# Joined routing and expert blocks with stationary weights in the downward products

### Which function is being tuned?

```
xn = layer_norm(x)
top2, weight = route(xn @ gate_w)           # 2 of 8 experts for each token
for e in range(8):                          # only the tokens that chose e
    h = gelu(xn_e @ W1[e] + b1[e])          # [slots, 256] @ [256, 1024]
    y_e = h @ W2[e] + b2[e]                 # [slots, 1024] @ [1024, 256]
x = x + weight_0 * y(choice 0) + weight_1 * y(choice 1)
```

### What does the change do?

The routing block and the expert block become one, without the barrier. The slots of expert block 0 no longer come back from HBM: VectorE makes a 0/1 matrix for each of 8 tiles of tokens by comparing slot numbers, and 16 products of TensorE with the normalized tokens give the turned rows. The scatter goes on for the other blocks. In the downward product 128 x 128 pieces of `W2` are now stationary and all slots of the block move; the result comes out with the width on the partitions, VectorE copies it to `Y_TURNED`, and TensorE turns it back (`turn_back`) within the next block's upward product. The downward product of a block now follows its own upward product and the turn of the next rows. The middle layer has 18 blocks of 192 slots. The fetches of the weights are split by use, the bias of `W2` has a fetch of its own, and the parameters of later layers are loaded in six cuts beside the first six expert blocks. The side work follows the first result of the experts. The functions that are only moved are left out of the diff below.

```diff
@@ -24,7 +24,7 @@
 HB = HID // P
 STATE, KSIZE, CHUNK = 64, 5, 16
 EXPERT_ROW = 2 * DC * HID + HB + D
-FREE_BLOCK = 2 * P
+FREE_BLOCK = 192
 FREE_BLOCKS = (2 * TOKENS + EXPERTS * (FREE_BLOCK - 1)) // FREE_BLOCK
 SLOTS = FREE_BLOCKS * FREE_BLOCK
 CLEARING = SLOTS // TILES
...
-    RANKS, COUNTS = PS[:, 2048:2176], PS[:, 2560:2688]
+    RANKS, COUNTS, NAMES = PS[:, 2048:2176], PS[:, 2560:2688], PS[:, 3072:3200]
     LOGITS = PS[:, 3584:3584 + TILES * EXPERTS]
-    DOWN = [PS[:, 3072:3072 + D], PS[:, 3584:3584 + D]]
+    DOWN = [PS[:, 3072:3584], PS[:, 3584:4096]]
     ident = K["ident"]
...
+        Y_TURNED = [work(size), work(size)]
+        SLOT_NAMES, ONE_HOT = HT[0][:, 0, :], [HT[1][:, t, :] for t in range(TILES)]
...
+        def fetch_down(sp, n, expert):
+
+            rows = stacked(layer + "_experts", expert)
+            w = WEIGHTS[n % 2]
+            sp.dma_start(w[:, 2048:4096], rows[:, 2048:4096]).then_inc(S(f"w2 {n % 2}"), 16)
+
+        def fetch_bias(sp, n, expert):
+
+            sp.dma_start(B2[n % 2], stacked(layer + "_experts", expert)[:, 4096 + HB:EXPERT_ROW]).then_inc(S(f"b2 {n % 2}"), 16)
+
...
+        def first_weights(sp, expert):
+
+            rows, w = stacked(layer + "_experts", expert), WEIGHTS[0]
+            for at, to in ((0, 2048), (4096, 4096 + HB)):
+                sp.dma_start(w[:, at:to], rows[:, at:to]).then_inc(S("first up"), 16)
+            for at, to in ((2048, 4096), (4096 + HB, EXPERT_ROW)):
+                sp.dma_start(w[:, at:to], rows[:, at:to]).then_inc(S("first down"), 16)
+
...
                 sp.dma_start(GATE_W[:], dram[layer + "_gate_w"]).then_inc(S("gate_w"), 16)
+                if not capacity:
+                    sp.wait_ge(S("slots"), 1)
+                first_weights(sp, expert_of(sp, 0))
                 side.load(aside)
+                sp.wait_ge(S("y zero"), 1)
+                for u, (at, m) in enumerate(parts):
+                    sp.dma_start(slots_out[at:at + m, :], Y[1][0:m, u, :]).then_inc(S("zeros stored"), 16)
+                expert = expert_of(sp, 1)
+                fetch_up(sp, 1, expert)
+                fetch_down(sp, 1, expert)
+                fetch_bias(sp, 1, expert)
                 sp.wait_ge(SCATTERED, 16 * 2 * TILES * turn)
+                fetch_rows(sp, 1)
+                for n in range(blocks):
+                    if n + 2 < blocks:
+                        expert = expert_of(sp, n + 2)
+                        if n:
+                            sp.wait_ge(S("slots turned"), n)
+                        fetch_rows(sp, n + 2)
+                        sp.wait_ge(S("gelu"), (n + 1) * HB)
+                        fetch_up(sp, n + 2, expert)
+                    if n + 2 < blocks:
+                        sp.wait_ge(S("down"), DC * (n + 1))
+                        fetch_down(sp, n + 2, expert)
+                    sp.wait_ge(S("y"), (n + 1) * n_parts)
+                    if n + 2 < blocks:
+                        fetch_bias(sp, n + 2, expert)
+                    for u, (at, m) in enumerate(parts):
+                        sp.dma_start(slots_out[(n + 1) * size + at:(n + 1) * size + at + m, :], Y[n % 2][0:m, u, :])\
+                            .then_inc(S(f"y stored {n % 2}"), 16)
+                    for name, at, params in next_params:
+                        share = -(-width(params) // 6)
+                        if n < 6:
+                            cut = slice(n * share, min((n + 1) * share, width(params)))
+                            sp.dma_start(PARAM[:, at + cut.start:at + cut.stop], dram[name][:, cut]).then_inc(PARAMS_LOADED, 16)
+                    if n == 0 and layer == "l2f":
+                        whole = width(PARAMS_C[:5])
+                        sp.dma_start(PARAM[:, 0:whole], dram["params_c"][:, 0:whole]).then_inc(PARAMS_LOADED, 16)
+                        for half_ in range(2):
+                            sp.dma_start(PARAM[64 * half_:64 * half_ + 64, whole:width(PARAMS_C)],
+                                         dram["params_c"][0:64, whole:width(PARAMS_C)]).then_inc(PARAMS_LOADED, 16)
+                sp.wait_ge(S("y stored 0"), 16 * n_parts * ((blocks + 1) // 2))
+                sp.wait_ge(S("y stored 1"), 16 * n_parts * (blocks // 2))
+                sp.wait_ge(S("zeros stored"), 16 * n_parts)
...
-                side.sizes_tensor(pe)
-                pe.wait_ge(S("rows"), 16 * len(parts))
-                turn_slots(ROWS[0])
+                nc.tensor.matmul(NAMES, K["ones"], K["tri"], start=True, stop=True).then_inc(S("names"), 1)
+                for t in range(TILES):
+                    pe.wait_ge(S("one hot"), t + 1)
+                    for q in range(DC):
+                        last = nc.tensor.matmul(TURNED[q][:, 0:size], XN_ALL[:, t, q * P:(q + 1) * P], ONE_HOT[t],
+                                                start=(t == 0), stop=(t == TILES - 1))
+                last.then_inc(S("first turned"), 1)
+
+                def up(n):
+                    if n:
+                        pe.wait_ge(S(f"w1 {n % 2}"), 32 * loads(n))
+                        pe.wait_ge(S("slots here"), DC * n)
+                    else:
+                        pe.wait_ge(S("first up"), 32)
+                        pe.wait_ge(S("first slots"), DC)
+                    for j in range(HB):
+                        k = n * HB + j
+                        if k >= 4:
+                            pe.wait_ge(S("gelu"), k - 3)
+                        product(PS[:, k % 4 * 512:k % 4 * 512 + size], lambda q: W1[n % 2][:, q, j * P:(j + 1) * P],
+                                lambda q: SLOTS_T[n % 2][:, q, :], DC).then_inc(S("up"), 1)
+                        if n and j == 1:
+                            turn_back(n - 1)
+                        if n == 1 and j == 5:
+                            pe.wait_ge(S("y"), n_parts)
+                            side.sizes_tensor(pe)
+                    if n and n + 1 < blocks:
+                        turn_rows(n + 1)
+
+                def turn_rows(n):
+                    pe.wait_ge(S(f"rows {n % 2}"), 16 * n_parts * loads(n))
+                    turn_slots(ROWS[n % 2])
+
+                def down(n):
+                    if n:
+                        pe.wait_ge(S(f"w2 {n % 2}"), 16 * loads(n))
+                        pe.wait_ge(S("y"), n * n_parts)
+                    else:
+                        pe.wait_ge(S("first down"), 32)
+                    pe.wait_ge(S("gelu"), (n + 1) * HB)
+                    for i in range(DC):
+                        product(DOWN[i][:, 0:size], lambda q: W2[n % 2][:, q, i * P:(i + 1) * P], lambda q: HT[n % 2][:, q, :], HB)\
+                            .then_inc(S("down"), 1)
+
+                def turn_back(n):
+                    for u, (at, m) in enumerate(parts):
+                        if u < 2:
+                            pe.wait_ge(S("down kept"), DC * (n + 1))
+                        else:
+                            pe.wait_ge(S("y"), n * n_parts + u - 1)
+                        for i in range(DC):
+                            last = nc.tensor.transpose(DOWN[u % 2][0:m, i * P:(i + 1) * P], Y_TURNED[i][:, at:at + m], ident)
+                        last.then_inc(S("down turned"), 1)
+
+                up(0)
+                down(0)
+                turn_rows(1)
+                for n in range(1, blocks):
+                    up(n)
+                    down(n)
+                turn_back(blocks - 1)
...
+                for n in range(blocks):
+                    if n:
+                        act.wait_ge(S(f"w1 {n % 2}"), 32 * loads(n))
+                    else:
+                        act.wait_ge(S("first up"), 32)
+                    if n >= 2:
+                        act.wait_ge(S("down"), (n - 1) * DC)
+                    for j in range(HB):
+                        k = n * HB + j
+                        act.wait_ge(S("up"), k + 1)
+                        nc.scalar.activation(HT[n % 2][:, j, :], PS[:, k % 4 * 512:k % 4 * 512 + size],
+                                             ACT.Gelu, bias=B1[n % 2][:, j:j + 1]).then_inc(S("gelu"), 1)
...
+                dve.wait_ge(S("names"), 1)
+                for at in range(0, size, P):
+                    n = min(P, size - at)
+                    c.go(nc.vector.tensor_scalar(SLOT_NAMES[:, at:at + n], NAMES[:, 0:n], at - 1.0, None, ALU.add))
...
+                for t in range(TILES):
+                    c.go(nc.vector.tensor_scalar(ONE_HOT[t], SLOT_NAMES, SLOT[:, t:t + 1], None, ALU.is_equal))
+                    c.settle()
+                    nc.vector.scalar_tensor_tensor(ONE_HOT[t], SLOT_NAMES, SLOT[:, TILES + t:TILES + t + 1], ONE_HOT[t],
+                                                   ALU.is_equal, ALU.add).then_inc(S("one hot"), 1)
-                side.vector(dve, c)
-                keep_slots(dve, 0, 0)
-        end()
...
+                dve.wait_ge(S("first turned"), 1)
+                for q in range(DC):
```

(123 more changed lines are left out.)

### Where does the old version spend its time?

How to read it: one execution, slowest core, us unless ns; L and a number is a source line. 1 busy time by engine, 2 the same in 40 slices (tenths; PEclk the granted TensorE clock), 3 DMA queues, 4 the chain that set the end, 5 groups by cost and what they waited for, 6 DMA issues and landing times. The chain is left out here.

```text
span 1910.0 us, 23535 instructions
## 1 busy us (share of the span) xinstructions
PE 1428.0 (75%) x8677; PEld 1021.4 (53%) x8678; DVE 746.4 (39%) x2590; ACT 540.2 (28%) x1176; POOL 265.3 (14%) x270
## 2 busy tenths in 40 slices
PE   6999998419995489415988999729999836629993
PEld 3567766317773255204665666518877713417672
DVE  7662456640102464895265641120111146720102
ACT  2223764102120235125354531103222113102120
POOL 0001443040003106000222100030000032030003
PEclk9999999759997689756999999959999967859996
DMA  5120000254341310000000000034555330114432
GB/s 220 45 105 4 15 18 1 96 207 150 125 150 58 70 33 1 1 0 34 12 23 24 13 1 0 1 119 165 184 186 176 111 132 1 36 62 145 130 135 77
DMA packets 59651, 146.52 MB, mean 77 GB/s; under 512 B 16181, under 2 KB 40786, under 8 KB 50834
## 3 DMA queue, kind: packets, MB, share of 16 engines
q1 hardware_dynamic: 54930, 132.43, 20.2%
q0 software_dynamic: 4608, 12.59, 2.1%
HBM read 124.09 MB, written 20.89 MB: 76 GB/s over the span
## 5 line engine op out<-in xcount | busy, mean ns | idle before, releaser
L347 PE MATMUL PS<-work 128*128 128x256 f32 (+4 forms) x2312 | 535.4, 392 | 13.7 <-PEq L272 10.9
L347 PEld LDWEIGHTS PS<-work 128*128 128x128 f32 (+2 forms) x2312 | 420.4, 184 | 118.4 <-issue 27.5
L1553 ACT ACTIVATE work<-PS,work 128x256 f32<-128x256 f32 (+2 forms) x248 | 121.6, 490 | 374.9 <-PE PS L347 374.9
L347 PE MATMUL PS<-XNT_all,params 128*128 128x512 f32 (+2 forms) x432 | 175.6, 553 | 7.2 <-DVE work L764 2.4
L1571 DVE TENSOR_TENSOR work<-PS,work 128x256 f32<-128x256 f32 (+2 forms) x78 | 33.0, 423 | 255.0 <-PE PS L347 255.0
L1588 POOL DMA_INDIRECT work<-slots_out,work x48 | 45.5, 948 | 611.5 <-SPq L1584 426.7
L347 PE MATMUL PS<-params,work 128*128 128x256 f32 (+1 forms) x488 | 107.0, 367 | 29.6 <-DVE X L1808 19.6
L1561 DVE COPY work<-PS 128x256 f32<-128x256 f32 (+2 forms) x56 | 22.3, 440 | 253.9 <-PE PS L1285 253.9
L347 PEld LDWEIGHTS PS<-XNT_all,params 128*128 128x128 f32 (+1 forms) x432 | 70.6, 184 | 78.3 <-issue 66.3
L347 PEld LDWEIGHTS PS<-params,work 128*128 128x128 f32 x488 | 82.5, 195 | 47.0 <-issue 32.4
L1285 PE MATMUL PS<-constants,work 128*128 128x128 f32 x156 | 25.3, 285 | 102.7 <-DMA work<-slots_in 102.7
(11 more groups left out here) (369 smaller groups left out, 2078.8 us busy)
## 6 DMA issues: line engine op xcount, KB each, us to landing
work<-l2f_experts SPq DMA_DIRECT2D x28, 1024.0 KB, 5.2
work<-l0f_experts SPq DMA_DIRECT2D x14, 1024.0 KB, 5.2
work<-l3f_experts SPq DMA_DIRECT2D x14, 1024.0 KB, 5.2
slots_out<-work SPq DMA_DIRECT2D x68, 128.0 KB
work<-ctxT SPq DMA_DIRECT2D x16, 512.0 KB, 8.6
work<-slots_in SPq DMA_DIRECT2D x62, 128.0 KB, 2.1
params<-params_e SPq DMA_DIRECT2D x1, 4354.0 KB, 31.2
XN_all<-ctx SPq DMA_DIRECT2D x8, 512.0 KB, 3.3
```

Source lines behind the costliest of these rows:

```text
L347: last = nc.tensor.matmul(out_, lhsT(i), rhs(i), start=(first and i == 0), stop=(last_ and i == n - 1))
L1553: nc.scalar.activation(HT[n % 2][:, j, :], PS[:, k % 4 * 512:k % 4 * 512 + size], ACT.Gelu, bias=B1[n % 2][:, j:j + 1]).then_inc(S("gelu"), 1)
```

### How fast was the old version?

| what | value |
|---|---|
| time, median of 3 runs | 1914.78 us (1911.51 to 1915.05) |
| the profiled execution, its time and its span | 1911.8 us, 1910.0 us |
| TensorE busy | 1428.0 us, 75% of the span |
| VectorE, ScalarE, GpSimd busy | 746.4, 540.2, 265.3 us |
| mean DMA over the span | 77 GB/s |
| 360 to 429 us, end of the first routing: TensorE busy, clock, DMA share | 11.53 us, 0.54, 0.52 |
| 429 to 595 us, first expert blocks: the same | 163.33 us, 0.99, 0.38 |
| 1270 to 1500 us, middle expert blocks: the same | 196.53 us, 0.94, 0.52 |
| 1640 to 1735 us, last routing: the same | 42.66 us, 0.66, 0.25 |
| 1735 to 1882 us, last expert blocks: the same | 140.44 us, 0.99, 0.34 |

### What happened to the run time?

New time over old: 0.9533, so faster.

The changed kernel took 1826.03 us (median, 1820.4 to 1829.13) against 1914.91 us before: a ratio of 0.9533, 95% interval 0.9502 to 0.9564. The profiled execution took 1820.4 us with a span of 1818.6 us, the quickest of its four.

The account below looks back on a forecast made before the run. Bounds: TensorE in the expert blocks and, before them, its wait for rows through HBM. Layer savings, costs counted, 29 + 24 + 43 = 96 us, less a few for unseen waits, gave 1820 us, range 1798 to 1850.

Parts of the forecast that it names:

- The mechanism that was put first: Expert layer starts: taking the HBM trip of rows off block 0's path, with 16 one-hot products and two copies instead.
- The start: First upward product: 18 us saved in each of first and last layer, 3 us more by clock; about 14 us remain in middle.
- Blocks of the last layer: Last layer: sixteen downward products over 269 slots cost 7.3 us instead of 10.4; 3 us a block saved, 24 in all.
- the end of the layer: Last turn back of each layer: a cost of 2 us.
- Blocks of the middle layer: Middle layer: 11.5 us a block over 192 slots, so 18 blocks take 207 us instead of 219, 12 saved.
- Blocks of the first layer: First layer with 320 slots: about 1.3 us a block saved, 10 in all.
- stall for the ternary side work: Cost set against the savings: 3 us of stall.
- The way to slower: Middle-block weights and parameters beside first blocks come late; each of 34 blocks waits 3 us, ending at 1925 us; slower 0.03.

### Why was the prediction right, and where its terms were off?

The forecast was 1820 us, the measured median 1826 us, 4.7% faster than before. The mechanism that was put first is the main cause: the joined blocks, in which one-hot products make the first rows, save 67 of the 89 us. With the downward products and the block size put back as they were, and only the joining left, the kernel took 1845.3 us against 1912.5 us before. The trip of the first rows through HBM is the largest part of it: with that alone put back into the changed kernel it took 1871.7 us, 45.7 us more. The rest, 19 us by the two medians (1845.3 to 1826.0 us) and 22 us by the savings, comes from `W2` standing still and the 192 slots; the stages from first scatter to first gather show 25.5 us for them, of which 16.6 lie in the last layer, 5.2 in the first and 3.7 in the middle.

That the total came so near is in part luck. By the forecast's own terms the three layers should have gained 26, 24 and 43 us; they gained 25.6, 32.1 and 38.3. The misses cancel, in the first layer among its own terms, and the sum itself was added up wrongly by 3 us. The new form of the blocks was rated too high: 46 us had been put on the blocks, with waits for rows counted in.

- *The start: 18 us saved in the first and last layer, 3 more for the warm clock, 14 in the middle.* The mechanism was right, and the sizes nearly. From the first scatter to the first upward product the first layer went from 34.0 to 11.6 us and the last from 29.1 to 10.2 us, 22.4 and 18.9 us saved. The first upward product went from 10.96 to 8.85 us in the first layer and from 10.40 to 7.51 us in the last. In the middle layer the second block's upward product began 13.9 us earlier after the first scatter (40.2 to 26.3 us).
- *Blocks of the last layer: 3 us each, 24 in all.* The mechanism was right: a part of 13 slots had paid for 256 moving columns like a full one. The steady blocks went from 19.3 to 19.9 us down to 16.7 us; with the slots stationary again in the changed kernel a block took 18.8 us, so the form is worth 2.1 us of it. But 24 us was too much, as the whole layer gained 38.3 us where 43 were forecast. Waits for rows had been counted in every block; the trace before shows 2.5 us of them over the layer's blocks. And the end of the layer costs more: from the last downward product to the first gather 8.3 us instead of 5.1, where 2 us had been allowed.
- *Blocks of the middle layer: 11.5 us each, 12 us saved.* The new block was right (11.7 us), but the saving was put down to the wrong part of the change. With the old form and the old block size in the joined kernel the stage took 238.4 us, only 3.7 us more than with both parts new. Its blocks took 14.7 us, the 14.6 us that the forecast had put for the kernel before; but in both kernels the first block lies under the scatter (the second upward product begins 26.1 and 26.3 us after the first scatter), so that 17 short blocks stand against 14 long ones, and the end is 1.5 us longer with the turn back (from the last downward product to the first gather 7.6 us instead of 6.1). The larger part of the 32.1 us (24 had been forecast) came with the joining: the start, and the waits for rows in the kernel before, 12.9 us in that stage. There a steady block took 15.4 us (1339.80 to 1355.18) with a wait of about 0.9 us, as these lines of its timeline show (the first is the request for the rows that are turned at 1339.80):

```profile
1335.36 0.82 SPq L1462 DMA_DIRECT2D work<-slots_in  x2
...
1339.80 0.66 PE L1285 MATMUL PS<-constants,work 128*128 128x128 f32 x4 [0.92 <-DMA work<-slots_in]
...
1355.18 0.66 PE L1285 MATMUL PS<-constants,work 128*128 128x128 f32 x4 [0.90 <-DMA work<-slots_in]
```

- *The two parts of the new form do not add up in the middle layer.* With 256 slots the stationary `W2` makes the stage 7.8 us longer, since the parts are full and only the turn back is new; with 192 slots it makes it 26.2 us shorter.
- *Blocks of the first layer: 1.3 us each, 3 us of stall for the ternary side work.* Both were put too high. A steady block went from 20.2 or 20.3 to 19.4 us, 0.8 to 0.9 us; with the slots stationary again it took 20.3 us. The side work's stall showed as a wait of 0.81 us, a product of 0.35 us and a wait of 0.25 us, 1.4 us in all. The prediction's terms for this layer add up to 26 us, not to the 29 that its sum used; measured were 25.6, as the start gave 4.4 us more than its term.
- *Left out: the routing itself.* Numbering the slots and a third counting product make the way to the slot numbers 1.0 us longer: from the start of the weights' reciprocal to that of the slot numbers it took 5.82 us before and 6.79 us after in the first layer, and 5.82 us again in the changed kernel with the numbering left out and the rows fetched from HBM. The landmarks ahead of each scatter lie 1.3 to 1.6 us further apart; what the rest of that is was not found.
- *The way to slower: weights that come late.* It did not happen. In the middle stage the DMA share rose from 0.51 to 0.69 and TensorE still had work for 183.06 of 185 us.

What the joining saves beside the HBM trip is some 21 us (67 less 45.7), an estimate, as the two were measured on different forms of the blocks. How much of it belongs to the missing barrier, to rows asked for earlier, or to the first downward product that now lies under the scatter was not tried one by one. The 12.9 us of row waits in the middle stage before are gone from the steady blocks after.

The last result worth its explanation is what 192 slots did to the kernel before: 1986.6 us, 74 us slower. There the rows of a block are asked for only when the results of an earlier one are ready, and can be turned some 4.4 us later with 256 slots (the lines above) as with 192 (4.3 us). A shorter block leaves less work in that time: the wait grows from 0.9 us to 2.2 to 3.4 us, and behind such waits most blocks ran at a granted clock of 0.82 to 0.90 instead of 1.00. In the changed kernel the request goes out a whole block earlier (issued at 1284.23, used at 1296.81), and no wait is left between blocks.

### What carries over to other kernels?

When a product's stationary side is cut into parts of 128 that don't fill, let the other operand stand still: a part of 13 rows costs as much as one of 128 (380 and 381 ns an instruction), and the turn back costs about 1 us a block. With full parts it is a loss (15.15 us a block instead of 14.70). A gather that only permutes rows which are still on the chip can be made by 0/1 products for the first block, while the trip through HBM goes on for the rest. Before blocks are made smaller, look how long ahead of use each transfer is asked for, and try parts of a change together: in the middle layer of the joined kernel the smaller block alone cost 22.5 us and the stationary `W2` alone 7.8 us, and both together saved 3.7 us.

### What did the runs show of the hardware that was not expected?

Waits of 2.2 to 3.4 us in each block came with a lower granted clock: with 192 slots in the kernel before, the products behind such a wait ran at 0.82 to 0.90 of the full clock on average, and took 1.4 to 2.9 us longer than the 12.6 us at 1.00. Within one such block the clock was 0.50 (the level of 1.2 GHz) from 1372.6 to 1378.6 us and 1.00 again from 1380.6 us on. Behind the first of these waits (2.16 us) it stayed at 1.00. In the kernel before with 256 slots the waits were 0.7 to 1.2 us and once 2.09 us, and the granted clock of that stage (1310 to 1510 us) was 1.00. The Trainium skill, page "TensorE: Matmul & The Clock Gate", section "HAM oscillation — how this bites in real kernels", describes a loop whose DMA wait in each pass leaves the products behind it at the low clock, pass after pass; this trace agrees in the blocks at 0.82 to 0.90, which have a stretch at the low level near their start.
